# One block for the first attention, a new end for it, and expert weights split by three engines

## The diff under test

Stage a's first block is dropped. Its loads, splits and fills move into the main block, each with a semaphore of its own, with the loads in a new order. ScalarE takes the first values between its first two casts of queries and keys. At the end, the projection of the last batch is cut into two halves by heads; the inverse sums are spread by four products with a 0/1 matrix (one_row) instead of through memory; the spare copy is done in the middle of the stage.

In stage c the weights of experts 3 to 7 are split beside the tiles: each tile of experts 1 to 5 casts half a matrix on ScalarE in four pieces of 512 columns and subtracts on VectorE. GpSimd splits experts 1 and 2 as before, and for the others at least one piece, or the four of the second half if the expert before had one tile only. Weights are loaded three experts ahead. The second bias is awaited just before the first result is written, and the landing of a tile's result is awaited at the start of the next tile on GpSimd.

```diff
 # stage a
-        with ExitStack() as ctx2:
-            raw = {n: ctx2.enter_context(nc.sbuf_tensor(f"a_raw_{n}", [P, f], F32)) for n, (_, f) in names.items()}
-            with nc.Block() as block:
...
+        raw = {n: sb(f"raw_{n}", [P, f]) for n, (_, f) in names.items()}
...
+                raw_for("q")
+                raw_for("k")
                 latents_for(0)
+                for dst, src in ((sin, rope_s), (cos, rope_c)):
+                    sp.dma_start(dst[:], src).then_inc(tables_in, 16)
+                raw_for("v")
+                for dst, src in ((ident, ident_d), (neg_blocks, neg_blocks_d)):
+                    sp.dma_start(dst[:], src).then_inc(masks_in, 16)
                 swap(0)
                 swap(1)
                 part_for(0)
+                sp.dma_start(wo[:], wo_t).then_inc(wo_in, 16)
+                sp.dma_start(one_row[:], one_row_d).then_inc(one_row_in, 16)
...
+                    if u == 2 * NP:
+                        sp.wait_ge(stored, 16)
+                        sp.dma_start(tokens(x1, B), tokens(x1, 0)).then_inc(spare_done, 16)
-                spread(UNITS // GROUP - 1)
                 store(B - 1)
                 sp.wait_ge(stored, 16 * B)
-                sp.dma_start(tokens(x1, B), tokens(x1, 0)).then_inc(spare_done, 16)
...
+                def project_last(half):
+                    if not half:
+                        pe.wait_ge(norm_done, NP // 2 * (B - 1) + NP // 4)
...
+                    for p in range(half * NP // 2, (half + 1) * NP // 2):
+                        if half:
+                            pe.wait_ge(last_norm, p - NP // 2 + 1)
+                        for t in range(NT):
+                            last = nc.tensor.matmul(last_bank[t], att[:, (NP * (B - 1) + p) % RA, t * P:(t + 1) * P],
+                                                    wo[:, p * D:(p + 1) * D], start=(p == 0), stop=(p == NP - 1))
+                            if p == NP - 1:
+                                last.then_inc(last_out, 1)
+
+                def spread_last():
...
+                    for g in range(GROUP):
+                        nc.tensor.matmul(spread_bank[g], one_row[:, g, :], inv[:], start=True, stop=True).then_inc(last_spread, 1)
...
-                for t in range(NT):
-                    project_out(B - 1, t)
+                project_last(0)
+                spread_last()
+                project_last(1)
 # VectorE, end of stage a
-                for k in (UNITS // 2 - 2, UNITS // 2 - 1):
-                    normalise(k)
+                for g in range(GROUP):
+                    u = UNITS - GROUP + g
+                    dve.wait_ge(last_spread, g + 1)
+                    nc.vector.tensor_tensor(att[:, u % RA, :], att[:, u % RA, :], spread_bank[g], ALU.mult).then_inc(last_norm, 1)
...
 # ScalarE, start of stage a
-                qk_high(0)
-                qk_high(1)
+                for n in names:
+                    act.wait_ge(raw_in[n], 16)
+                    nc.scalar.copy(w_hi[n][:], raw[n][:]).then_inc(w_split, 1)
                 for i in range(2):
                     values(0, 0, i)
+                    qk_high(i)
 # stage c, SyncE
-                    if e >= 1 and e + 2 < NE:
-                        if e >= 2:
-                            sp.wait_ge(splits, e - 1)
-                        load_weights(sp, e + 2)
+                    if e + 3 < NE:
+                        wait_split(sp, e)
+                        load_weights(sp, e + 3)
                     with sp.Fori(0, tiles_of(sp, e)) as i:
                         load(row_of(e, i))
 # stage c, ScalarE: by_engines(e) is e >= 1 and e + 2 < NE; a piece is 512 columns of half i % 2
+                def cast(e, i, k):
+                    w, at = piece(e, i, k)
+                    nc.scalar.copy(w_hi[w][:, at], raw[w][:, at]).then_inc(cast_done[k], 1)
...
+                            if by_engines(e) and not m % 2:
+                                cast(e + 2, i, m // 2)
                         x_high()
 # stage c, VectorE
                 x_low()
-                dve.sem_inc(y_free, 1)
-                dve.wait_ge(b2_in, 16)
...
+                            if by_engines(e) and m % 2 and m < MC - 1:
+                                split_low(e + 2, i, m // 2)
                         x_low()
+                        if by_engines(e):
+                            split_low(e + 2, i, PIECES // 2 - 1)
+                            seen(dve, low_done, PIECES // 2)
+                        dve.wait_ge(b2_in, 16)
                         seen(dve, y_free, 1)
...
+                    if by_engines(e):
+                        dve.sem_inc(tile_splits, 1)
 # stage c, GpSimd (settle: await the landing, then y_free)
+                pool.sem_inc(y_sent, 16 * TB)
+                pool.wait_ge(raw_in[1], 16)
+                for k in range(CHUNKS):
+                    split_high(1, k * CHUNK)
+                    split_low(1, k * CHUNK)
+                pool.sem_inc(pool_splits, 1)
+                pool.wait_ge(raw_in[2], 16)
                 for e in range(NE):
...
+                    with pool.Fori(0, tiles_of(pool, e)) as i:
+                        settle()
+                        load_ids(row_of(e, i))
+                        if e == 0:
+                            split_high(2, (i % CHUNKS) * CHUNK)
+                        send()
+                        if e == 0:
+                            split_low(2, (i % CHUNKS) * CHUNK)
...
+                    if by_engines(e):
+                        pool.wait_ge(tile_splits, e)
+                        with pool.Fori(pool.value_load(late[0:1, e:e + 1], min_val=0, max_val=PIECES // 2 - 1), PIECES // 2) as i:
+                            split_high(e + 2, i * PIECE + WIDE // 2, PIECE)
+                            split_low(e + 2, i * PIECE + WIDE // 2, PIECE)
                         pool.sem_inc(splits, 1)
...
+                settle()
```

More of the change, by code:

```diff
@@ L53 @@
 CHUNK = WIDE // CHUNKS
+PIECES = 8
+PIECE = WIDE // PIECES
 EPS = 1e-5
@@ L665, with stage_a @@
 GROUP = 4
-def stage_a(nc, spent, wq_t, wk_t, wv_t, wo_t, rope_c, rope_s, neg_blocks_d, ident_d, part, latents, inverses, x1):
+def stage_a(nc, spent, wq_t, wk_t, wv_t, wo_t, rope_c, rope_s, neg_blocks_d, ident_d, one_row_d, part, latents, inverses, x1):
     with ExitStack() as ctx:
@@ L689, in stage_a @@
         row_max = sb("row_max", [P, 2, 2, DH])
-        loaded = sem("loaded")
+        one_row = sb("one_row", [P, GROUP, P])
+        raw_in = {n: sem(f"raw_{n}_in") for n in names}
+        tables_in = sem("tables_in")
+        masks_in = sem("masks_in")
+        wo_in = sem("wo_in")
+        one_row_in = sem("one_row_in")
+        last_spread = sem("last_spread")
+        last_norm = sem("last_norm")
+        last_out = sem("last_out")
+        last_added = sem("last_added")
         w_split = sem("w_split")
@@ L816, in stage_a @@
                 number("neg", u + 1)
-        for t in range(NT):
-            number("out", B - 1, t)
+        spread_bank = [pT[:, 0, :], pT[:, 1, :], pA[:], pD[:]]
+        last_bank = [pG[t // 2][:, t % 2, 0:D] for t in range(NT)]
         def wait_filled(eng, *what):
@@ L842, in store @@
                 def store(b):
-                    wait_read(sp, "out", b, NT - 1)
+                    if b == B - 1:
+                        sp.wait_ge(last_added, NT)
+                    else:
+                        wait_read(sp, "out", b, NT - 1)
                     sp.dma_start(tokens(x1, b), x_t[:]).then_inc(stored, 16)
@@ L864, in spread, with raw_for @@
                                      inverses[g % 2, h, :, :].unsqueeze(0).to_broadcast([64, GROUP, S])).then_inc(inv_in, 16)
+                def raw_for(n):
+                    sp.dma_start(raw[n][:], names[n][0]).then_inc(raw_in[n], 16)
+                raw_for("q")
+                raw_for("k")
                 latents_for(0)
+                for dst, src in ((sin, rope_s), (cos, rope_c)):
[3 more added lines that the diff above has]
+                    sp.dma_start(dst[:], src).then_inc(masks_in, 16)
                 swap(0)
@@ L973, in project_out @@
                     pair, done = begin("out", b, t)
+                    if not b and not t:
+                        pe.wait_ge(wo_in, 16)
                     pe.wait_ge(norm_done, NP // 2 * (b + 1))
@@ L979, in project_out @@
                     last.then_inc(done, 1)
+                def project_last(half):
+                    if not half:
+                        pe.wait_ge(norm_done, NP // 2 * (B - 1) + NP // 4)
+                        for n in (len(rounds) - 2, len(rounds) - 1):
+                            pe.wait_ge(round_read[n % 2], n // 2 + 1)
+                    for p in range(half * NP // 2, (half + 1) * NP // 2):
[7 more added lines that the diff above has]
+                def spread_last():
+                    pe.wait_ge(one_row_in, 16)
+                    pe.wait_ge(inv_done, 2 * (UNITS // GROUP))
```

(110 more changed lines are left out.)

## The program it belongs to

```python
xn = layernorm(x)                       # x: 8 x 512 x 256, float32
x = x + latent_attention(xn) + ffn(xn)  # 16 heads of 64, softmax over 512 keys, rotary
xn = layernorm(x)
x = x + linear_attention(xn) + moe(xn)
# moe: each of 4096 tokens goes to its 2 best of 8 experts:
#   h = relu(xt @ W1[e] + b1[e]);  out += sel[:, e:e+1] * (h @ W2[e] + b2[e])
```

## The kernel as it stood

| what | before |
|---|---|
| time, median of 3 (lowest to highest) | 2141.55 us (2141.39 to 2142.24) |
| the profiled execution: time / span | 2146.12 / 2144.4 us |
| busy: TensorE, VectorE, ScalarE, GpSimd | 88%, 58%, 42%, 62% |
| activation into h / h_hi in stage c (288 each) | 481 / 478 ns |
| cast of x in stage c, 128x256 (74) | 384 ns |
| cast 128x512 to float32r early in stage b | 0.60 us |
| h_lo on VectorE in stage c, mean of 288 | 749 ns |
| wait of VectorE on the bias load at stage c's start | 10.79 us on the chain |
| one tile late in stage c (2036.61 to 2048.43 us) | 11.82 us |

### Its profile

How to read it: one execution, slowest core, us unless ns; L and a number is a source line. 1 busy time by engine, 2 the same in 40 slices (tenths; PEclk the granted TensorE clock), 3 DMA queues, 4 the chain that set the end, 5 groups by cost and what they waited for, 6 DMA issues and landing times. The chain is left out here.

```text
span 2144.4 us, 35007 instructions
## 1 busy us (share of the span) xinstructions
PE 1887.9 (88%) x12812; PEld 1311.8 (61%) x12812; DVE 1249.5 (58%) x1748; ACT 900.7 (42%) x1537; POOL 1333.1 (62%) x854
## 2 busy tenths in 40 slices
PE   5996599999999999999999947888874999997898
PEld 4886344544545454454545425666653899997898
DVE  5773466567566656656566525777651666565443
ACT  5884244434343433424344304333311455554455
POOL 3643388778687887868788613464552666666533
PEclk9998799999999999999999978999986999999999
DMA  3323213232231323223132222222324333333222
GB/s 134 109 99 134 59 40 79 50 99 50 70 79 30 99 50 99 50 70 80 30 99 50 60 83 74 60 74 63 81 65 149 79 80 84 75 84 76 35 46 41
DMA packets 82465, 159.15 MB, mean 74 GB/s; under 512 B 14705, under 2 KB 64113, under 8 KB 76401
## 3 DMA queue, kind: packets, MB, share of 16 engines
q1 hardware_dynamic: 67312, 133.79, 22.4%
q0 software_dynamic: 14592, 18.40, 5.3%
q10 hardware_dynamic: 432, 5.24, 0.6%
HBM read 81.23 MB, written 44.17 MB: 58 GB/s over the span
## 5 line engine op out<-in xcount | busy, mean ns | idle before, releaser
L1123 ACT ACTIVATE a_pr<-a_pT 128x1024 f32<-128x1024 f32 x256 | 261.9, 1023 | 427.5 <-PE a_pT L946 427.5
L1156 POOL TENSOR_TENSOR a_total<-a_total,a_pr 128x1024 f32<-128x1024 f32 x128 | 320.8, 2506 | 148.0 <-ACT a_pr L1123 147.7
L1028 DVE TENSOR_REDUCE a_row_max<-a_pG 128x2 f32<-128x1024 f32 x256 | 309.1, 1220 | 149.2 <-PE a_pG L920 149.1
L2073 DVE TENSOR_TENSOR c_h_lo<-c_h,c_h_hi 128x256 fp32r<-128x256 f32 x288 | 210.9, 749 | 193.7 <-ACT c_h_hi L2052 176.2
L959 PE MATMUL a_pA<-a_pr,a_v 128*64 128x512 f32 x1024 | 276.6, 618 | 0.1
L2052 ACT ACTIVATE c_h<-c_pU,c_b_c 128x256 f32<-128x256 f32 x288 | 138.5, 481 | 233.4 <-PE c_pU L103 231.8
L1156 POOL TENSOR_TENSOR a_total<-a_pr 128x1024 f32<-128x1024 f32 x64 | 151.7, 2371 | 57.4 <-ACT a_pr L1123 57.2
L1137 POOL TENSOR_TENSOR a_by_cos<-a_by_cos,a_swapped 128x1024 f32<-128x1024 f32 x64 | 155.5, 2430 | 48.9 <-DMA a_swapped<-a_by_sin 48.9
L1022 DVE TENSOR_TENSOR a_by_sin<-a_pG,a_sin 128x1024 f32<-128x1024 f32 x64 | 78.3, 1224 | 143.0 <-PE a_pG L103 138.0
L1144 POOL TENSOR_TENSOR a_qk_lo<-a_by_cos,a_qk_hi 128x1024 fp32r<-128x1024 f32 x64 | 157.6, 2463 | 2.3 <-ACT a_qk_hi L1093 2.3
L2109 POOL DMA_INDIRECT out_x<-c_y,c_ids x72 | 114.8, 1594 | 40.7 <-DVE c_y L2081 21.5
(11 more groups left out here) (254 smaller groups left out, 4887.9 us busy)
## 6 DMA issues: line engine op xcount, KB each, us to landing
a_swapped<-a_by_sin SPq DMA_DIRECT2D x256, 128.0 KB, 2.3
a_inv_by_head<-mid_inverses SPq DMA_DIRECT2D x32, 512.0 KB, 5.9
c_x_t<-mid_rows SPq DMA_DIRECT2D x37, 272.0 KB, 2.8
mid_latents<-f_c_parts SPq DMA_DIRECT2D x8, 1024.0 KB, 3.9
a_latent_parts<-mid_latents SPq DMA_DIRECT2D x8, 1024.0 KB, 7.3
d_raw<-in_weights SPq DMA_DIRECT2D x3, 2048.0 KB, 7.9
c_raw<-in_weights SPq DMA_DIRECT2D x3, 2048.0 KB, 8.3
f_x_t<-in_x SPq DMA_DIRECT2D x8, 512.0 KB, 3.8
```

The source lines that it names most:

```text
L1028: nc.vector.reduce_max(row_max[:, u % 2, :, t], pair[:], AX.X).then_inc(read, 1)
L1123: nc.scalar.activation(pr[:, n % RP, :, :], pT[:], ACT.Exp, scale=SCALE).then_inc(exp_done, 1)
L1156: nc.gpsimd.tensor_tensor(total[:, u % 2, :, :], before, pr[:, n % RP, :, :], ALU.add).then_inc(summed, 1)
L2073: nc.vector.tensor_tensor(h_lo[:, m % RH, :], h[:, m % RH, :], h_hi[:, m % RH, :], ALU.subtract).then_inc(h_lo_done[m % RH], 1)
```

## Measured

Faster: a run takes 2.5% less time than it did.

| | before | after |
|---|---|---|
| median of 4 runs (lowest to highest) | 2141.89 us (2141.39 to 2142.78) | 2088.50 us (2082.32 to 2089.96) |
| ratio, 95% interval | | 0.9745 (0.9725 to 0.9765) |
| profiled execution: time / span | 2146.12 / 2144.4 us | 2087.60 / 2085.9 us |
| h_lo on VectorE in stage c, mean of 288 | 749 ns | 526 ns |
| GpSimd busy in the span | 1333.1 us | 1271.8 us |

The change took 53.4 us, 2.5%. TensorE was busy for 1887.9 us in the profile before and for 1886.4 us in the one after, so what went is time in which it stood idle.

The account below looks back on a forecast made before the run. TensorE was taken to bound both changed stages except at three idle places. Gains of 13 us at the first attention's start, 13 at its end and 15 in the experts sum to 41, so 2100 us (2083 to 2115, 8 in 10).

Parts of the forecast that it names:

- a net 15 in the experts: Expert stage: 20 us back from GpSimd's splits, no gain in ScalarE's cycle, 5 us lost at its start; net 15 us.
- The start: First attention's start: one block, latents third in queue, two splits ahead, first product near 210 us; 13 us gained.
- ScalarE's new order: First attention's start: ScalarE takes the values before the second cast, freeing the first scores; about 2 of 13 us.
- The end: First attention's end: half the projection in the wait, no memory trip or spare copy; next stage near 1264.5; 13 us.
- the projection behind the spread: First attention's end: about 8 us of projection remain behind the spread.
- The middle of the experts: Middle expert tiles: ScalarE's work makes some 11 us in a cycle, so 12.6 us a tile, no gain.
- The experts with one tile: Five tiles taking 86 us, waiting for GpSimd's splits: these shrink to half a matrix, mostly hidden; 20 us back.
- The experts' start: Expert stage's start: third weight load ahead of the first tile, first result waits for GpSimd's split; 5 us lost.
- The bias wait: Expert stage's start: this wait goes away, set against the 5 us lost there; no size of its own.

## Afterwards

### Why the prediction was right, and where its terms were off

The forecast was 2100 us (2083 to 2115), from 13 us at the first attention's start, 13 at its end and a net 15 in the experts. The kernel took 2088.5 us. The two ends gave 17.0 and 17.7 us, by the mechanism that was forecast. The experts gave 18.2 us, but their sum came out near by luck: the middle tiles gave 9.2 us where nothing was forecast, and the experts with one tile 12.2 where 20 was.

**Main cause.** TensorE's idle places were taken away: it was busy for 1887.9 us before and 1886.4 after. With only the first attention changed and the expert stage as before, the kernel took 2104.9 us against 2138.6 on that chip, 33.8 us less. The expert stage gives the rest (497.8 us before, 479.6 after), and there it is the split of the weights leaving GpSimd: with only the splits put back there, the stage took 503.4 us.

**The start, 13 us forecast, 17.0 measured.** The mechanism was right: loads in the order of need, two splits ahead of the first product, which came at 210.7 us (210 forecast), the first rotation at 215.4 (215). ScalarE's new order was mis-sized. It was to free the first scores and was given about 2 us of the 13; with the old order put back, the first exponential came 5.1 us later. The steady part behind it kept its length (986.6 and 987.1 us), so a start that is earlier moved everything.

**The end, 13 us forecast, 17.7 measured.** The forecast let the next stage begin 13 us earlier than 1277.5 us, not counting the shift of the start. Step by step, from the timelines before, after, and with no projection in the wait: the half projection in the wait 5.0 us (26.2 against 21.2 us); the way from the reciprocals' end to the projection 6.2 us (11.2 against 5.0, the trip through memory against four products); the projection 2.8 us (16.8 against 14.0), because before it began at a granted clock of 0.50 after 14.6 us of idleness, and in the run without the projection in the wait it ran at 1.00; the spare copy 3.7 us (the projection's end to the next stage, 7.5 against 3.8). The clock's share was missing from the sum, and the projection behind the spread was put at about 8 us where it took 7.1.

**The middle of the experts, no gain forecast, 9.2 us measured over 19 steps.** This is the step that failed. The forecast added ScalarE's 16 activations at 0.48 us, four casts and two copies to some 11 us, took ScalarE's chain for what sets the pace, and expected tiles of 12.6 us. The durations overlap. The timeline after shows two activations of one tile:

```profile
1858.21 0.48 ACT L2126 ACTIVATE c_h<-c_pU,c_b_c 128x256 f32<-128x256 f32 x1 [0.80 <-PE c_pU L105]
...
1858.58 0.47 ACT L2126 ACTIVATE c_h_hi<-c_pU,c_b_c 128x256 fp32r<-128x256 f32 x1
...
1858.94 0.62 ACT L2112 CAST c_w_hi<-c_raw  x1
```

Starts lie 0.37 us apart, so 16 of them are 5.9 us and not 7.7. Over the 14 steps from the 9th to the 23rd tile ScalarE was busy for 122.05 of 167.46 us, overlaps counted once: 8.7 us a tile, and TensorE waited for no cast or activation. Most of these tiles, all with casts, took 11.82 us (transposes at 1833.30, 1845.12 and 1856.94 us in the chain after), as long as those without. The Trainium skill, "ScalarE: Activation LUTs", in the section on what an ACT_TABLE_LOAD costs, says that back-to-back activations overlap by about 93 ns; the trace is near that, with 0.11 us in these rows.

The other half of that step was not seen at all: what the split beside the tiles did to VectorE, and through it to TensorE. TensorE's waits for the low part h_lo over the same 15 tiles (9th to 24th tile's transposes; us in total, times, longest): before, with the splits put back on GpSimd, and with a useless GpSimd subtraction added behind each tile, whose result nobody reads.

```profile
PE c_pY L101 <- DVE c_h_lo L2073: 9.7, 8, 2.3
```

```profile
PE c_pY L103 <- DVE c_h_lo L2148: 8.8, 7, 2.5
```

```profile
PE c_pY L103 <- DVE c_h_lo L2153: 15.4, 15, 2.5
```

After, no such wait is left. The 15 tiles took 192.4 us before and 179.6 after, 12.8 less, and 9.7 of this are these waits; the other 3 us are put down to no wait. (The first five steps, where GpSimd still splits beside the tiles, got 1.4 us longer.) Low parts that met a GpSimd subtraction ended 0.3 us after it. In the run with the useless subtraction one took 3.19 us instead of 0.43 beside a GpSimd operation of 2.98, the mean rose from 452 to 803 ns, and the expert stage took 512.9 us instead of 479.6. So VectorE's slowing is the main cause in the middle tiles. GpSimd's own row, which the added work lengthens too, did not set their pace: in these 15 tiles VectorE's results waited 0.3 us in all for GpSimd, and 2.1 us in the kernel after. In the stretch of one-tile experts GpSimd's row did count, and 10.7 of the 33 us fall there.

The Trainium skill, "SBUF — State Buffer", in "Who interferes with whom", says that a VectorE operation with both inputs in SBUF contends with a GpSimd operation that reads SBUF, that this is an exclusive lock, and that the order of issue decides who blocks. The trace agrees with its 3.19 us; the order is not clear in it, as other low parts that were held (3.95 us before, at 1755.46 us) have records that begin ahead of the subtraction's.

**The experts with one tile, 20 us forecast, 12.2 measured.** Direction right, size off. Half a matrix was to be hidden behind the next tile. It isn't: five steps still take 74.0 us where 59.1 would be undisturbed, and the chain after runs through GpSimd's four pieces there, one after the other:

```profile
1914.13 1.82 POOL out_x L2196
1915.95 1.17 POOL d_w_hi L2175
...
1924.84 0.66 POOL d_w_hi L2175
1925.68 1.31 POOL d_w_lo L2180
```

From the send to the last piece 12.9 us pass on GpSimd, more than a tile, and the next result waits for GpSimd to come round.

**The experts' start, 5 us lost forecast, 3.3 measured.** Right, and for the reasons given, the place of the first tile behind a third load of weights and the first result's wait for GpSimd's split. Behind the weights of expert 3 the first tile took 7.22 us to land. With it ahead of them, the third tile came 3.9 us earlier and the stage was 4.4 us shorter. VectorE's first result waited 6.9 us for GpSimd to split expert 1, and 7.0 with the first tile ahead. The bias wait that went away did not pay for this.

The terms give 17.0 + 17.7 + 18.2 = 52.9 us, near the 53.4 of the medians. The two profiles differ by 58.5 us. Most of the rest lies in the stage between, whose code is the same but for one small operation: it takes 369.1 us in the one profile before and 355.0 to 366.8 us in the seven others. That it is variation fits the medians, which leave 0.5 us for it; what makes it vary isn't shown.

### What to carry to other kernels

Work on GpSimd that nobody waits for can still set the pace, if VectorE has operations like this case's low parts beside it, with both inputs in SBUF: look for the same operation with two lengths (0.43 and 3.19 us here) before moving work to GpSimd "for nothing". When an engine's load is added up, use the distance between starts, not durations (0.37 against 0.48 us here). At the border of two stages count the idle wait, the lower clock behind it and every copy that may go elsewhere; together they were 34 us here, at two places that take 4% of the span.

### What was not expected of the hardware

- TensorE's granted clock was 0.71 on average in the 4.9 us behind a wait of only 3.5 us, and 0.50 in the 3.8 us behind one of 14.6 us.
- A 128x1024 subtraction on GpSimd took 2.34 to 2.39 us at the expert stage's start before, and about 2.97 us right behind a tile's sends, before and with the useless subtraction alike. VectorE isn't the difference: it had low parts beside three of the four short ones (from 1664.65 us on). In the long ones the record begins while that of the second send still runs (at 1756.15 us, where the send ends at 1756.72); from the send's end to the subtraction's end it is 2.40 us.
- Stage b, the same but for one small operation, took between 355.0 and 369.1 us in eight profiles, more than some of the effects studied here; comparing stages by their own marks showed differences of 4 to 5 us that the whole times did not.
